# Filled matmul ramp, grouped register loads, three bfloat16 parts for the late blocks, and one queue for the scratch loads

**Profiler page.** The page is one execution under the profiler, slowest core; times in us unless marked ns, Lnnn a source line. Parts: engine busy times, 40 slices in busy tenths (PEclk is TensorE's granted clock), DMA queues, the critical chain, the costliest instruction groups (busy, mean ns, idle before and its releaser), DMA issues.

```text
span 81.4 us, 1877 instructions
## 1 busy us (share of the span) xinstructions
PE 67.0 (82%) x531; PEld 62.4 (77%) x531; DVE 41.5 (51%) x183; ACT 37.0 (45%) x114; POOL 44.1 (54%) x71
## 2 busy tenths in 40 slices
PE   4995030898279799999999999999999999969940
PEld 1295030597159599999999999999999999959930
DVE  2297978979991004353447342632256732242560
ACT  1566317300133330667666666667667767530000
POOL 5175744257777877878778544555557645400000
PEclk9999555555555556999999999999999999999999
DMA  0829999151678899889997110478797731038433
GB/s 10 264 55 313 299 386 392 41 193 50 221 237 230 235 307 342 313 288 275 242 375 289 36 64 32 110 217 192 250 288 252 219 134 42 32 69 265 181 129 129
DMA packets 8954, 16.28 MB, mean 200 GB/s; under 512 B 1328, under 2 KB 4400, under 8 KB 8944
## 3 DMA queue, kind: packets, MB, share of 16 engines
q1 hardware_dynamic: 6400, 11.80, 46.3%
q0 software_dynamic: 1152, 2.36, 9.2%
q10 hardware_dynamic: 1392, 2.00, 6.7%
HBM read 13.27 MB, written 2.88 MB: 199 GB/s over the span
## 4 chain that ended last, share of the span: by engine, by line
PE 74%; DVE 12%; issue 5%; DMA 3%; ACT 1%; DVEq 1%
PE bank L830 27%; PE bank L822 16%; PE bank L850 13%; PE bank L858 7%; PE bank L797 4%; DMA x_sb<-in_x 3%; PE bank L813 3%; DVE sq L525 2%; DVE ssq L530 2%; PE bank L837 2%; DVE in_r L599 2%; PE bank L793 2%; DVE where L554 1%; ACT xs L484 1%; DVE order L551 1%
## 5 line engine op out<-in xcount | busy, mean ns | idle before, releaser
L480 ACT ACTIVATE h<-bank,par_sb 128x128 f32<-128x128 f32 x92 | 28.9, 364 | 17.6 <-PE bank L830 8.7
L427 POOL DMA_INDIRECT z<-y_sb,idx_z x20 | 20.2, 1012 | 12.5 <-DVE y_sb L697 10.4
L830 PE MATMUL bank<-h,w_sb 128*128 128x128 f32 x184 | 25.8, 286 | 0.0
L830 PEld LDWEIGHTS bank<-h,w_sb 128*128 128x128 f32 x184 | 24.0, 204 | 0.0
L697 DVE SCALAR_TENSOR_TENSOR y_sb<-bank,cw_row,b_w 128x128 f32<-128x128 f32 x23 | 8.1, 351 | 22.5 <-PE bank L850 22.5
L421 POOL DMA_INDIRECT xg<-in_x,idx_g x16 | 15.7, 981 | 6.8 <-issue 4.6
L822 PE MATMUL bank<-xs,w_sb 128*128 x92 | 16.0, 300 | 1.7 <-ACT xs L484 1.7
L822 PEld LDWEIGHTS bank<-xs,w_sb 128*128 128x128 f32 x92 | 13.3, 209 | 2.9 <-issue 2.8
L850 PE MATMUL bank<-w_sb,h 128*128 x92 | 14.1, 276 | 0.7 <-DVE y_sb L697 0.7
L850 PEld LDWEIGHTS bank<-w_sb,h 128*128 128x128 f32 x92 | 12.1, 192 | 0.9 <-issue 0.9
L691 DVE TENSOR_SCALAR b_w<-b_bc,cw_row 128x128 f32 x23 | 6.6, 286 | 0.0
(11 more groups left out here) (126 smaller groups left out, 61.7 us busy)
## 6 DMA issues: line engine op xcount, KB each, us to landing
w_sb<-in_weights SPq DMA_DIRECT2D x23, 384.0 KB, 4.2
w_sb<-in_weights SPq DMA_DIRECT2D x1, 1024.0 KB, 7.4
z<-blank ACTq DMA_DIRECT2D x1, 1024.0 KB, 7.1
b_bc<-in_params SPq DMA_DIRECT2D x1, 512.0 KB, 4.9
z_sb<-z SPq DMA_DIRECT2D x2, 256.0 KB, 3.6
z_sb<-z ACTq DMA_DIRECT2D x2, 256.0 KB, 4.1
x_sb<-in_x SPq DMA_DIRECT2D x3, 128.0 KB, 2.8
z<-y_sb,idx_z POOLq DMA_INDIRECT x20, 3.6
```

Source lines behind the costliest of these rows:

```text
L427: nc.gpsimd.indirect_dma_start(out=z, out_offset=bass.IndirectOffsetOnAxis(ap=idx_z[:, k:k + 1].bitcast(U32), axis=0), in_=y_sb[:, k, :], ...
L480: nc.scalar.activation(out_sb[:, j % 2, m, :], z_ps(j, m), ACT.Relu, bias=columns_of(e, m)).then_inc(done, 1)
L830: last = nc.tensor.matmul(z2_ps(j, n), w2(j)[:, k, n, :], h1[:, j % 2, k, :], start=k == 0, stop=k == K - 1)
```

**Starting point.**

| quantity | value |
|---|---|
| median of 3 runs | 82.59 us |
| the profiled execution, its own time | 83.1 us |
| its span in the trace | 81.4 us |
| TensorE matmul busy | 67.0 us (82%), 531 instructions |
| VectorE busy | 41.5 us (51%) |
| ScalarE busy | 37.0 us (45%) |
| GpSimd busy | 44.1 us (54%) |
| chain that ended last | TensorE 74%, VectorE 12%, issue 5%, DMA 3% |
| DMA traffic | 16.28 MB, mean 200 GB/s |

**Reference program.**

```python
xn = rms_w * (x * rsqrt(mean(x * x, -1, keepdims=True) + 1e-6))
gate_w = softmax(xn @ wg_W + wg_b + (cond @ gg_W + gg_b))
topk_w, topk_i = top_k(gate_w, 2)
cw = sum(one_hot(topk_i, 8) * topk_w[..., None], axis=-2)
h1 = relu(einsum('bsh,ehm->bsem', x, W1) + b1)
h2 = relu(einsum('bsem,emn->bsen', h1, W2) + b2)
out_e = einsum('bsen,enh->bseh', h2, W3) + b3
return x + einsum('bseh,bse->bsh', out_e, cw)
```

**Patch.** Matmuls with no use for their result (`filler`) are put ahead of `end_ps`, ahead of the table matmuls and between the first four steps of the block pipeline; they write parts of PSUM banks that hold nothing at that time. TensorE loads 8 and 4 of its registers ahead of the pipeline, and the others four at a time inside it. The results of the late blocks are split in three bfloat16 parts, block 20 on GpSimd and blocks 21 and 22 on VectorE, and each late float32 matmul becomes three bfloat16 ones; the order of the late matmuls goes by block, with the two halves apart only for the last block. SyncE issues all four loads from the scratch rows.

```diff
--- before.py
+++ after.py
@@ -154,7 +154,9 @@
         blank = sb("blank", [P, 512])
         iota_t = sb("iota_t", [P, TT, P])
         token_f = sb("token_f", [P, LATE])
-        late_oh = sb("late_oh", [P, LATE, TT, P])
+        late_oh = sb("late_oh", [P, LATE, TT, P], BF16)
+        y_part = sb("y_part", [P, LATE, 3, H], BF16)
+        y_rest = sb("y_rest", [P, LATE, H])
         o_sb = sb("o_sb", [P, TT, H])
         z = nc.dram_tensor("z", [C * T + NS * P, H], F32, kind="Internal").ap()
 
@@ -275,6 +277,8 @@
         token_f_done = sem("token_f_done")
         late_oh_done = sem("late_oh_done")
         late_mm = sem("late_mm")
+        y_part_done = sem("y_part_done")
+        y_part_pool = sem("y_part_pool")
         xs_mm = sem("xs_mm")
         xs_done = sem("xs_done")
         z1_full = sem("z1_full")
@@ -335,7 +339,7 @@
                 load(j)
             for k in range(NS):
                 sp.wait_ge(z_out[k], 16)
-            for q in (0, 2):
+            for q in range(QUARTERS):
                 sp.dma_start(z_sb[:, quarter_tiles(q), :, :], z_d[:, quarter_tiles(q), :, :]).then_inc(z_in[q], 16)
             for q in (0, 2):
                 sp.wait_ge(o_done, q + 1)
@@ -434,6 +438,15 @@
             pool.wait_ge(idx_z_done, 1)
             for k in range(NS):
                 scatter(k)
+            with nc.allow_low_precision(reason="parts of 8 bits whose sum is the float32 value"):
+                pool.wait_ge(y_done, NS + 1)
+                nc.gpsimd.tensor_copy(y_part[:, 0, 0, :], y_sb[:, NS, :]).then_inc(y_part_pool, 1)
+                pool.wait_ge(y_part_pool, 1)
+                nc.gpsimd.tensor_tensor(y_rest[:, 0, :], y_sb[:, NS, :], y_part[:, 0, 0, :], ALU.subtract).then_inc(y_part_pool, 1)
+                pool.wait_ge(y_part_pool, 2)
+                nc.gpsimd.tensor_copy(y_part[:, 0, 1, :], y_rest[:, 0, :]).then_inc(y_part_pool, 1)
+                pool.wait_ge(y_part_pool, 3)
+                nc.gpsimd.tensor_tensor(y_part[:, 0, 2, :], y_rest[:, 0, :], y_part[:, 0, 1, :], ALU.subtract).then_inc(y_part_pool, 1)
 
         @block.scalar
         def _(act):
@@ -497,8 +510,6 @@
             for k in range(NS):
                 act.wait_ge(z_out[k], 16)
             for q in (1, 3):
-                act.dma_start(z_sb[:, quarter_tiles(q), :, :], z_d[:, quarter_tiles(q), :, :]).then_inc(z_in[q], 16)
-            for q in (1, 3):
                 act.wait_ge(o_done, q + 1)
                 act.dma_start(out_d[:, quarter_tiles(q), :], o_sb[:, quarter_tiles(q), :]).then_inc(stored[1], 16)
 
@@ -701,6 +712,17 @@
                 nc.vector.tensor_scalar(late_oh[:, i, :, :], iota_t[:, :, :], token_f[:, i:i + 1], None, ALU.is_equal) \
                     .then_inc(late_oh_done, 1)
 
+            def y_parts(i):
+                with nc.allow_low_precision(reason="parts of 8 bits whose sum is the float32 value"):
+                    dve.wait_ge(y_done, NS + i + 1)
+                    nc.vector.tensor_copy(y_part[:, i, 0, :], y_sb[:, NS + i, :]).then_inc(y_part_done, 1)
+                    dve.wait_ge(y_part_done, 4 * i - 3)
+                    nc.vector.tensor_tensor(y_rest[:, i, :], y_sb[:, NS + i, :], y_part[:, i, 0, :], ALU.subtract).then_inc(y_part_done, 1)
+                    dve.wait_ge(y_part_done, 4 * i - 2)
+                    nc.vector.tensor_copy(y_part[:, i, 1, :], y_rest[:, i, :]).then_inc(y_part_done, 1)
+                    dve.wait_ge(y_part_done, 4 * i - 1)
+                    nc.vector.tensor_tensor(y_part[:, i, 2, :], y_rest[:, i, :], y_part[:, i, 1, :], ALU.subtract).then_inc(y_part_done, 1)
+
             dve.wait_ge(b3_in, 16)
             dve.wait_ge(cw_row_done, 1)
             for i in range(3, NB + 3):
@@ -708,6 +730,8 @@
                     xs_copy(i)
                 weigh_b3(i - 3)
                 y_copy(i - 3)
+                if i - 3 > NS:
+                    y_parts(i - 3 - NS)
                 if i == 4:
                     scratch_rows()
                 if i == 8:
@@ -761,6 +785,12 @@
             pe.wait_ge(cond_done, 2)
             nc.tensor.matmul(cond_ps, cond_cols[:, :], gg_sb, start=True, stop=True).then_inc(gate_mm, 1)
 
+            def filler(b, n, columns):
+                for i in range(n):
+                    nc.tensor.matmul(bank[b][:, 0:columns].rearrange("p (o q) -> p o q", o=columns // P), warm[:, :],
+                                     warm[:, :].rearrange("p (o q) -> p o q", o=1).to_broadcast([P, columns // P, P]),
+                                     start=True, stop=True)
+
             pe.wait_ge(chosen_done, 1)
             pe.wait_ge(tri_set, 2)
             nc.tensor.matmul(rank_ps, before[:, :], chosen[:, :, :], start=True, stop=False)
@@ -773,9 +803,11 @@
                 last = nc.tensor.matmul(count_ps, chosen[:, t, :], ones[:, 0:1], start=t == 0, stop=t == TT - 1)
             last.then_inc(rank_mm, 1)
 
+            filler(4, 4, 4 * P)
             pe.wait_ge(nblk_done, 1)
             pe.wait_ge(tri_set, 3)
             nc.tensor.matmul(end_ps, upto[:, :], nblk[:, :], start=True, stop=True).then_inc(end_mm, 1)
+            filler(4, 1, 4 * P)
             pe.wait_ge(terms_done, 1)
             pe.wait_ge(steps_of_done, 1)
             for i in range(2):
@@ -802,9 +834,9 @@
             for t in range(4):
                 hold_x(t)
             pe.wait_ge(start_done, 1)
-            start = load_registers(pe, start_i, 0, NB, "p_start")
+            start = load_registers(pe, start_i, 0, 8, "p_start")
             pe.wait_ge(expert_done, 1)
-            expert = load_registers(pe, expert_i, 0, NB, "p_expert")
+            expert = load_registers(pe, expert_i, 0, 4, "p_expert")
 
             def turn(k):
                 pe.wait_ge(xg_in[k], 16)
@@ -852,25 +884,38 @@
 
             def late(i, first):
                 if first == 0:
-                    pe.wait_ge(y_done, NS + i + 1)
+                    if i == 0:
+                        pe.wait_ge(y_part_pool, 4)
+                    else:
+                        pe.wait_ge(y_part_done, 4 * i)
                     pe.wait_ge(late_oh_done, i + 1)
                 for t in range(first, first + 4):
-                    last = nc.tensor.matmul(acc_ps(t), late_oh[:, i, t, :], y_sb[:, NS + i, :], start=False, stop=i == LATE - 1 and t % 4 == 3)
+                    for c in range(3):
+                        last = nc.tensor.matmul(acc_ps(t), late_oh[:, i, t, :], y_part[:, i, c, :], start=False,
+                                                stop=i == LATE - 1 and t % 4 == 3 and c == 2)
                 if i == LATE - 1:
                     last.then_inc(late_mm, 1)
 
+            filler(3, 2, 4 * P)
             turn(0)
+            filler(3, 2, 3 * P)
             layer1(0)
             turn(1)
+            filler(3, 2, 3 * P)
             layer1(1)
             layer2(0)
             turn(2)
+            filler(3, 1, 4 * P)
             layer1(2)
             place_rows()
             turn(3)
             layer2(1)
             layer3(0)
             for i in range(4, NB + 3):
+                if i % 2 == 0 and len(start) < NB:
+                    start += load_registers(pe, start_i, len(start), min(4, NB - len(start)), "p_start")
+                if i % 2 == 1 and len(expert) < NB:
+                    expert += load_registers(pe, expert_i, len(expert), min(4, NB - len(expert)), "p_expert")
                 if i < NT:
                     turn(i)
                 if i - 1 < NB:
@@ -878,9 +923,11 @@
                 if i - 2 < NB:
                     layer2(i - 2)
                 layer3(i - 3)
+            for i in range(LATE - 1):
+                for first in (0, 4):
+                    late(i, first)
             for first in (0, 4):
-                for i in range(LATE):
-                    late(i, first)
+                late(LATE - 1, first)
 
     return nc
```

**Predicted.** TensorE was taken to bound the kernel from its first turn to the last late matmul; 82.6 - 4.3 (ramp) - 0.6 (tail) = 77.7, with a little for new waits 78.0 us, range 76.6 to 80.4.

**Outcome.** Run time went down by 4.7%.

| | median of all runs | range | runs |
|---|---|---|---|
| before | 82.66 us | 82.55 to 82.75 | 4 |
| changed | 78.97 us | 78.26 to 80.10 | 4 |

The ratio is 0.9526 with a 95% interval of 0.9452 to 0.9600: the change makes the kernel 3.7 us faster. The ratio compares the runs nearest to each kernel's fastest; since the spread itself turned out to be the matter, every median and range in this document is of all runs of a kernel. The profiled execution of the changed kernel took 80.1 us, the longest of its four; its span is 78.3 us.

The account below looks back on a forecast made before the run.

Parts of the forecast that it names:

- The ramp: First turn (21.28 us) to fourth block's first layer (33.01 us): full clock sooner, start near 28.6 us, 4.3 us saved.
- the step to the fillers: Ahead of and in the ramp: fillers close TensorE's gaps from 11 us on, so the clock rises near 20 us.
- The register loads: Before the first turn: smaller loads take part of the 1.18 us wait, but nothing counted.
- the forecast's step: Before the first turn: its gather ends no sooner with smaller register loads, so nothing counted.
- The tail: Late matmuls: 72 bfloat16 take 4.0 us, 1.4 less than 48 float32; VectorE's additions set the end, so 0.6 us counts.
- the splitting: Tail: splitting the last block, four VectorE operations of about 1.1 us, hides behind the other two blocks.
- The single queue for the scratch loads: Loads from the scratch rows: one queue for them is worth about nothing.
- the new limit that the forecast named: Ramp after the clock rises: gathers, one every 1.25 us, and the third block's weights become the limit.
- The other side: Slower kernel: no sooner clock rise, fillers cost 2.6 us, bfloat16 pairs at 0.11 us cost 2.6 more: 87.8 us; slower 0.05.

**Why the prediction came out as it did.**

The forecast was 78.0 us in a range of 76.6 to 80.4 us; 78.97 us were measured. Direction and range held, but the sum did not hold term by term.

**The main cause.** The kernel before runs most of its ramp, the first four steps of the block pipeline, with TensorE at half rate (until 32 us in its trace), and the changed kernel does so no longer (full rate near 20.8 us). What a late rise costs was measured on two executions of the changed kernel, one with and one without its fillers, on one chip and with an equal opening: they took 79.06 and 83.32 us, and the fourth block's first layer started at 29.09 and 33.40 us. All of the 4.3 us lies in the ramp, where the same matmuls take 0.71 or 1.22 us.

Two parts of the change share in the gain, and their shares overlap. In medians, with the bfloat16 parts and the single queue in place throughout:

| | 46 loads at once | grouped loads |
|---|---|---|
| no fillers | 82.29 us (6 runs) | 78.95 us (8 runs) |
| fillers | 79.80 us (7 runs) | 78.70 us (6 runs) |

The 82.29 us are from another chip than the other three; the kernel before took 82.87 us there and 82.73 us here. So the fillers are worth 2.5 us with all loads at once and 0.25 us with grouped ones, and the grouping is worth 3.3 us without fillers and 1.1 us with them: once one of the two is in, the other has little left to gain. Added alone to the kernel before, the fillers gave 2.0 us (83.07 to 81.07 us) and the grouping 1.5 us (82.87 to 81.33 us). With both taken back, the rest of the change gave 0.6 us (82.87 to 82.29 us). In one order of several, fillers, loads, rest: 2.0 + 1.1 + 0.7 = 3.8 us, against 3.7 and 4.0 us measured for the whole on two chips.

**The ramp: the size was right for one outcome, the step to the fillers was not.** The forecast said that the fillers bring the full rate near 20 us and save 4.3 us. The rate came near 20.8 us in the changed kernel's trace, and the two executions above are 4.3 us apart. But the forecast took the one profiled execution of before, where the clock rose at 32 us, for what every execution does, and it took it that closed gaps bring the rise. Neither holds for every execution. The changed kernel without fillers had its rise at 19 us in one trace and at 33 us in another; it ran at 77.35 to 79.55 us in 10 of 12 runs, and at 83.32 us in 2. And with the fillers in and all 46 loads at once, TensorE was never idle for more than 0.2 us from 12.12 us to 21.34 us, and the rate stayed at half (3.76 us for the transposes that hold x); it rose near 26.5 us.

Over the traces of all these kernels, one each, the rate rose inside those transposes in 5 of 6 with fillers and in 2 of 5 without. Where it did not, it rose near 26.5 us with fillers and at 31 to 33 us without. That the fillers make an earlier rise likelier fits these counts and the times where all 46 loads stand at once: 2.0 us in the median when they were added to the kernel before (80.19 to 81.78 us in 4 runs, 81.48 to 84.16 us in 8 without), and 2.5 us in the table above. With the rest of the change in, grouped loads among it, 10 runs with fillers lie at 78.03 to 80.57 us with no outlier, against 2 outliers in 12 runs without, which can be chance; with grouping alone on the kernel before, 6 runs spread from 78.36 to 83.47 us.

Part of the forecast's good number is luck: it gave the fillers 4.3 us and the register loads nothing, and the two together gained 3.6 us (82.29 to 78.70 us). The fillers also seem to cost something: the three fastest runs without them took 77.35 to 77.67 us, the three fastest with them 78.03 to 78.39 us, on the same chip.

**The register loads: counted as nothing, worth 1.1 us or more.** The forecast held that the first gather would end no sooner than the idle 1.18 us before the first turn. In most traces it had landed: without the 46 loads the first turn started 0.05 us behind the last transpose (19.68 to 19.73 us), and with them a filler that waits for no data stood behind 1.40 us of idle time. In one of seven traces with grouped loads the forecast's step held, and the first turn waited 1.26 us for its gather. In the pipeline the loads cost some back: from the fourth block's first layer to the first late matmul it is 39.6 to 39.9 us with all loads ahead and 40.2 to 40.3 us with grouped ones. Why the grouping is worth up to 3.3 us, more than the idle time, is argued and not shown. In one trace (46 loads at once, no fillers) the first layers behind the idle time took 0.71 us and then 1.22 us, so the rate fell again; but in the trace of the kernel before with fillers the full rate outlasted 1.40 us of idle time, and in one with grouped loads and no fillers the rate stayed at half with no idle time at that place.

**The tail: right in mechanism and nearly in size.** 0.6 us were forecast from the bfloat16 parts, 0.68 us measured, from the first late matmul to the end of the last addition: 6.38 us before, 5.70 us after, and 6.38 us again with the float32 form and its order put back alone. The 72 bfloat16 matmuls took 4.18 us where 4.0 were forecast, and the splitting hid behind the first two blocks as forecast. The single queue for the scratch loads: nothing, as forecast, since those 6.38 us were the same with one queue and with two.

**The remainder.** The forecast started the fourth block at 28.6 us; in the changed kernel's trace it is 30.14 us. 1.1 us of that is the opening: the gate matmuls ran at half rate (3.42 us instead of 1.85 us), in a part that the change does not touch. Counted from the start of the VectorE operation that writes the gather indices, the fourth block's start moved from 16.48 to 12.51 us, 4.0 us. The third turn also waited 0.92 us for its gather, 5.10 us from issue to landing, the new limit that the forecast named; in the other trace of the changed kernel it did not wait.

**The other side.** The forecast's way to a slower kernel was no sooner rise, 2.6 us of filler, and bfloat16 matmuls at 0.11 us. In the changed kernel's two traces the rise came by the first turn, and the matmuls took 0.058 us each.

**What to carry to other kernels.**

When TensorE works in a stretch with short gaps, read its rate from the durations of like matmuls in several executions before pricing that stretch: one profile shows one outcome, and here the same kernel ran from 79.93 to 84.34 us on one chip. A change that makes an early rise likelier is worth the average of the outcomes it removes, not the difference seen in the one profile. And where two parts of a change act on the same loss, test each with the other in and out: here the same fillers were worth 2.5 us or 0.25 us.

Loading many registers ahead of a loop is not free: 46 loads stood as 1.2 to 1.4 us of idle TensorE, put down only to "issue", and loading the first few and the rest inside the loop took back 1.1 us where the fillers were in.

**What the runs showed of the hardware.**

TensorE's rate in the opening and in the ramp differs between executions of one kernel on one chip. The kernel before took 79.93 to 84.34 us in 11 runs on one chip and 82.55 to 82.75 us in 4 on another, so four close runs are no sign that the other outcomes don't exist. The mean granted clock of those 11 runs was printed as 0.845 to 1.000. The same 16 gate records took 1.85 to 2.03 us or 3.42 us; the 16 records that hold x took 3.37 to 3.56 us where the rate rose inside them and 3.76 us where it did not. The Trainium skill, page "TensorE: Matmul & The Clock Gate", section "Part 1: The HAM clock gate", says that the number of matmuls at the lower rate differs from run to run of one kernel, with the phase of the activity monitor at its start. That it differs, the two outcomes of the changed kernel without fillers (a rise at 19 us and at 33 us) agree with; no run here shows the phase.

The printed granted clock was 1.00 over the whole span in executions whose matmuls had the durations of half rate in the first 20 or 33 us. Where it printed a fall and a rise (0.50 from near 8 to 32 us before), the durations agreed with it.
